# An earlier finish of the previous image in the sampling stage, and code vectors added by accumulating gathers

### What does this kernel compute?

```python
x = x + attention(gn(x))
x = x + deform_sample(gn(x))     # offsets by a 3x3 convolution, then bilinear sampling
x = x + branches(gn(x))          # grouped convolutions with batch norms
def quantise(x, embeddings):     # embeddings: 64 x 256
    dis = sum(x*x) + sum(e*e) - 2 * x @ e
    return take(e.T, argmin(dis))
x = x + quantise(gn(x))
```

### Which lines change?

In the sampling stage the output of the previous image's last chunk and its completion move from behind the fifth product and the second weighing to right behind the third product. In the quantiser ScalarE copies the transposed x3 from PSUM to the result buffer, and the gather is an accumulating indirect DMA that adds the code vectors to that buffer in SBUF; VectorE's additions and the code buffer go. TensorE's transposes of x3 move to an earlier place in the image. The store waits for the gathers' semaphores, ScalarE waits for the store of two images ago, and VectorE waits for the gathers of two images ago. SyncE's loop over the images is unrolled.

```diff
                         products(m, p, c, 2)
+                        if c == 0 and not start:
+                            output(m - 1, 1 - p, 3, None)
+                            complete(m - 1, 1 - p)
...
                         if c > 0:
                             output(m, p, c - 1, stored(i, p, first))
-                        elif not start:
-                            output(m - 1, 1 - p, 3, None)
-                            complete(m - 1, 1 - p)
...
-            def store(m, p):
+            def store(m, p, count):
+                for g in range(NG + 1):
+                    sp.wait_ge(s_code[p][g], 16 * (2 * GT if g else 1) * count)
...
-            pairs(sp, body2)
-            sp.wait_ge(s_add, (NG + 1) * B)
-            store(B - 1, 1)
+            for i in range(NP):
+                body2(i, i == 0, i == NP - 1)
+            store(B - 1, 1, NP)
...
-                    if n == 2:
-                        if not first:
-                            pe.wait_ge(s_add, 4 * (m - 1) + 3)
...
-                    if n in (6, 10, 11):
-                        g = {6: 0, 10: 1, 11: 2}[n]
-                        if not (first and g == 0):
-                            pe.wait_ge(s_add, 4 * m + g)
+                    if n in (0, 1, 4, 7):
+                        g = (0, 1, 4, 7).index(n) - 1
+                        if not (first and g < 1):
+                            pe.wait_ge(s_res, 4 * m + g)
...
+            def tokens(m, p, g):
+
+                act.wait_ge(s_xt, (NG + 1) * m + g + 2)
+                if g < 0:
+                    act.activation(res[0:64, p, 0, :], ps[0:64, 6, 0:C], ACT.Copy).then_inc(s_res, 1)
+                else:
+                    act.activation(res[:, p, 1 + 2 * GT * g:1 + 2 * GT * (g + 1), :], ps[:, 6 + (g + 1) % 2, :].rearrange("p (t c) -> p t c", c=C),
+                                   ACT.Copy).then_inc(s_res, 1)
+
             def body2(i, first, last):
                 for p in range(2):
                     m = 2 * i + p
+                    if not first:
+                        act.wait_ge(s_out[p], 64 * i)
+                    tokens(m, p, -1)
+                    tokens(m, p, 0)
                     if not last:
                         relu_again(m + 2, p, i + 2)
+                    tokens(m, p, 1)
+                    tokens(m, p, 2)
...
-                    if not first:
-                        pool.wait_ge(s_add, (NG + 1) * (m - 1))
                     for n in range(TILES):
                         pool.wait_ge(s_ix, TILES * m + n + 1)
...
-                        pool.indirect_dma_start(out=code[0:rows, p, n, :], out_offset=None, in_=A["emb_t"],
-                                                in_offset=bass.IndirectOffsetOnAxis(ap=index[0:rows, p, n, 0:1], axis=0)).then_inc(s_code[g], 16)
+                        pool.wait_ge(s_res, (NG + 1) * m + g + 1)
+                        pool.indirect_dma_start(out=res[0:rows, p, n, :], out_offset=None, in_=A["emb_t"],
+                                                in_offset=bass.IndirectOffsetOnAxis(ap=index[0:rows, p, n, 0:1], axis=0),
+                                                compute_op=ALU.add).then_inc(s_code[p][g], 16)
...
-            def output_rest(m, p, count):
...
-            def output(m, p, g):
...
+                    if not first:
+                        for g in range(NG + 1):
+                            dve.wait_ge(s_code[p][g], 16 * (2 * GT if g else 1) * i)
                     for n in range(5):
                         pick(m, p, n)
-                    if not (first and p == 0):
-                        output(m - 1, 1 - p, 2)
```

More of the change, by code:

```diff
@@ L1592, in quantise @@
         index = sb("index", [P, 2, TILES, 8], U32)
-        code = sb("code", [P, 2, TILES, C])
         res = sb("res", [P, 2, TILES, C])
@@ L1622, in quantise @@
         s_ix = sem("index_ready")
-        s_code = [sem(f"codes_loaded{g}") for g in range(NG + 1)]
+        s_code = [[sem(f"codes_added{p}{g}") for g in range(NG + 1)] for p in range(2)]
         s_xt = sem("x3_transposed")
-        s_add = sem("output_ready")
+        s_res = sem("x3_tokens_ready")
         s_out = [sem(f"output_stored{p}") for p in range(2)]
@@ L1695, in body2 @@
                     if not (first and p == 0):
-                        sp.wait_ge(s_add, (NG + 1) * m)
-                        store(m - 1, 1 - p)
+                        store(m - 1, 1 - p, i + p)
                     if not last:
@@ L1799, in _ @@
                     mm.then_inc(s_sc, 1)
-                    if n == 2:
-                        if not first:
-                            pe.wait_ge(s_add, 4 * (m - 1) + 3)
[L1804 to L1807, removed]
-                    if n in (6, 10, 11):
-                        g = {6: 0, 10: 1, 11: 2}[n]
-                        if not (first and g == 0):
-                            pe.wait_ge(s_add, 4 * m + g)
-                        for t in range(GT):
-                            mm = pe.transpose(ps[:, 6 + (g + 1) % 2, P * t:P * (t + 1)], x3[:, p, P * (GT * g + t):P * (GT * g + t + 1)], ident[:])
+                    if n in (0, 1, 4, 7):
[3 more added lines that the diff above has]
+                        if g < 0:
+                            for h in range(2):
+                                mm = pe.matmul(ps[32 * h:32 * h + 32, 6, 0:C], x3[C * h:C * h + C, p, FULL:HS],
+                                               ident[C * h:C * h + C, C * h:C * h + C], start=True, stop=True)
+                        else:
+                            for t in range(GT):
+                                mm = pe.transpose(ps[:, 6 + (g + 1) % 2, P * t:P * (t + 1)], x3[:, p, P * (GT * g + t):P * (GT * g + t + 1)], ident[:])
                         mm.then_inc(s_xt, 1)
@@ L2044, in body2 @@
                         pick(m, p, n)
-                    output_rest(m, p, None if first else i)
-                    output(m, p, 0)
                     if follows:
@@ L2058, in body2 @@
                     pick(m, p, 12)
-                    output(m, p, 1)
             for i in range(NP):
                 body2(i, i == 0, i == NP - 1)
-            output(B - 1, 1, 2)
 def laid_out(inputs):
```

### Where does the old version spend its time?

One profiled execution on the slowest core, in us unless ns is written; L12 is line 12 of the kernel. 1 busy time (PEld: TensorE's weight loads), 2 busy tenths in 40 slices (PEclk: granted clock), 3 DMA queues, 4 the chain that ended last, 5 costly groups with the idle time before them and its releaser, 6 DMA issues. The chain is left out here.

```text
span 6903.6 us, 240594 instructions
## 1 busy us (share of the span) xinstructions
PE 5670.0 (82%) x103779; PEld 3877.9 (56%) x103779; DVE 5010.6 (73%) x8502; ACT 3546.3 (51%) x5176; POOL 2702.1 (39%) x1572
## 2 busy tenths in 40 slices
PE   6888888888886888888888888887899968676666
PEld 4666666666664666666666666663555546333332
DVE  7888888888884777777777777788222245888887
ACT  5777777777775556655555566553323223111111
POOL 5766766676773111211121112110000000677777
PEclk9999999999998999999999999998999989666666
DMA  1101011011102232233223322327455455454544
GB/s 34 32 22 32 23 32 32 22 32 28 25 23 46 49 63 51 51 67 60 51 51 65 61 51 51 65 42 166 96 112 111 107 159 203 108 134 124 136 124 97
DMA packets 380025, 490.28 MB, mean 71 GB/s; under 512 B 295648, under 2 KB 331744, under 8 KB 360544
## 3 DMA queue, kind: packets, MB, share of 16 engines
q1 hardware_dynamic: 353376, 449.37, 28.0%
q0 software_dynamic: 25600, 25.74, 1.7%
HBM read 342.80 MB, written 132.11 MB: 69 GB/s over the span
## 5 line engine op out<-in xcount | busy, mean ns | idle before, releaser
L1890 POOL DMA_INDIRECT qu_code<-in_emb_t,qu_index x800 | 754.2, 943 | 1524.8 <-DVE qu_index L2016 1340.1
L781 PE MATMUL df_ps<-df_xc,df_wc 64*64 64x392 f32 x9216 | 915.7, 525 | 228.4 <-ACT df_u L928 145.8
L1095 DVE TENSOR_TENSOR df_terms<-df_dxy,df_wt 128x1568 f32<-128x1568 f32 x512 | 1059.0, 2078 | 3.6
L455 POOL TENSOR_TENSOR at_shifted<-at_score,at_smax 128x1568 f32<-128x1568 f32 x256 | 722.1, 2821 | 627.9 <-DVE at_smax L533 625.0
L1001 POOL TENSOR_TENSOR df_dy<-df_xd 128x600 f32<-128x600 f32 x64 | 177.3, 2770 | 1983.8 <-PE df_ps L811 1944.0
L300 PE MATMUL at_psR<-at_ident,at_prob 128*128 128x128 f32 x4096 | 583.2, 291 | 251.4 <-POOL at_prob L460 144.1
L781 PEld LDWEIGHTS df_ps<-df_xc,df_wc 64*64 64x64 f32 x9216 | 422.3, 142 | 629.0 <-issue 491.3
L460 POOL TENSOR_TENSOR at_prob<-at_prob,at_rsum 128x1568 f32<-128x1568 f32 x256 | 732.7, 2862 | 1.1 <-DVE at_rsum L541 1.1
L300 PEld LDWEIGHTS at_psR<-at_ident,at_prob 128*128 128x128 f32 x4096 | 473.2, 148 | 323.7 <-ACT at_on L397 125.1
L912 ACT ACTIVATE df_u<-df_ps,df_bc 64x84 f32<-64x84 f32 (+3 forms) x768 | 259.2, 337 | 759.4 <-PE df_ps L781 598.6
L810 PE MATMUL df_ps<-df_terms,df_minus 64*64 64x196 f32 x5120 | 582.8, 332 | 80.4 <-DVE df_rows L1104 49.9
(11 more groups left out here) (259 smaller groups left out, 13064.3 us busy)
## 6 DMA issues: line engine op xcount, KB each, us to landing
qu_z<-z SPq DMA_DIRECT2D x64, 1568.0 KB, 6.6
df_ahead<-x SPq DMA_DIRECT2D x64, 826.0 KB, 16.2
df_raw<-x SPq DMA_DIRECT2D x64, 826.0 KB, 11.3
br_x<-x SPq DMA_DIRECT2D x128, 392.0 KB, 5.5
z<-br_z SPq DMA_DIRECT2D x256, 196.0 KB
x<-at_frame SPq DMA_DIRECT2D x16, 1740.5 KB
at_xtok<-in_x SPq DMA_DIRECT2D x32, 784.0 KB, 8.4
x<-df_x2o SPq DMA_DIRECT2D x64, 392.0 KB, 4.0
```

Source lines behind the costliest of these rows:

```text
L455: nc.gpsimd.tensor_tensor(shifted[:], score[:, n % 2], smax[:, n % 2].unsqueeze(2).to_broadcast([P, 32, TOK]), ALU.subtract).then_inc(s_su ...
L781: mm = pe.matmul(ps[out, k, 0:LC], wc[half, 3 * row + x, out], xc[half, y:y + RC, x:x + W], start=start, stop=stop)
L1095: dve.tensor_tensor(terms[:, (5 * c + j) % 4].rearrange("p t (y x) -> p t y x", x=W), taps, wt[:, c % 2, 1].rearrange("p t (y x) -> p t y ...
L1890: pool.indirect_dma_start(out=code[0:rows, p, n, :], out_offset=None, in_=A["emb_t"], in_offset=bass.IndirectOffsetOnAxis(ap=index[0:rows, ...
```

### How long did it take before?

| what | value |
|---|---|
| median of runs | 6887.76 us |
| profiled execution, its span | 6905.38 us, 6903.6 us |
| busy over the span: TensorE, VectorE, ScalarE, GpSimd | 5670.0, 5010.6, 3546.3, 2702.1 us |
| gathers: number, first and last start | 800, 5897.3 and 6894.2 us |
| 6500 to 6600 us: TensorE, VectorE, GpSimd busy | 69.39, 86.56, 75.56 us |
| 2600 to 5000 us: TensorE, VectorE, GpSimd busy | 2093.13, 1759.00, 400.31 us |

### What happened to the run time?

Run time went up by 6.5%.

The kernel takes 7335.67 us (median of 2 runs, 7332.28 to 7339.06) against 6887.76 us: a ratio of 1.065, with a 95% interval of 1.0627 to 1.0673. It is slower by 448 us.

The account below looks back on a forecast made before the run. The prediction took GpSimd's gathers to set the quantiser's pace and waits between engines to limit the sampling stage. It summed 6888 - 46 (sampling order) + 24 (dearer gathers and second wait) = 6866 us, range 6800 to 7090.

Parts of the forecast that it names:

- GpSimd sets the pace of the quantiser: Quantiser: gathers follow each other every 1.25 us, 0.94 work and 0.30 between; 800 make 998 us, about this part's length.
- VectorE's relief: Quantiser: VectorE loses four additions per image but was already ahead of GpSimd, so that alone buys nothing.
- The second wait of each gather: Quantiser, on GpSimd: allowed 0.03 us per gather, within the 24 us slower allowed together with the accumulation.
- the new waits on stored buffers: Quantiser: the new waits on code and stored buffers have an image of slack, about 31 us.
- the price of the accumulating form: Quantiser gathers on GpSimd: price nearly all fixed, so accumulation adds little, 0.03 us each; with the second wait 24 us slower.
- A dearer preparation on GpSimd: Quantiser gathers, strongest way to a slower kernel: 0.3 us more each, 7082 us; slower by over 2% had chance 0.25.
- the gain of the sampling order: Sampling stage: statistics come some 4.5 us earlier, the last two products later; 31 x 1.5 = 46 us won.
- 1.5 us per image: Sampling stage: row sums end near 3245.8 instead of 3243.2, convolution began at 3247.26; some 1.5 of 3.9 us won.

### Why was the prediction wrong?

The main cause: an indirect DMA that accumulates takes GpSimd 1.54 us to prepare, where the plain one takes 0.94. GpSimd issues 800 of them back to back and sets the end of the quantiser, so its stretch grew from 996.9 to 1474.6 us, by 477.7 us. Adding the accumulation alone to the kernel before gave 7369.3 us (one run) against 6910.6, with the same 1.545 us per gather; taking it alone out of the changed kernel gave 6898.5 us, with 0.945 us per gather.

- That GpSimd sets the pace of the quantiser was right. The gap between gathers is 0.30 us before and after.
- That VectorE's relief buys nothing there was right: with all the rewiring but plain gathers the stretch was 997.3 us against 996.9. The second wait of each gather and the new waits on stored buffers didn't delay GpSimd either, though in the changed kernel VectorE sat idle 462.7 us for the gathers of two images ago.
- The step that failed is the price of the accumulating form. The forecast read 0.91 us for 64 rows and 0.94 us for 128 as "nearly all fixed" and allowed 0.03 us more per gather; it measured 0.60. The slope of one form says how that form grows with rows, and nothing of the fixed part of another. The accumulating form took 1.34 us for 32 rows (in a run with every gather cut to 32 rows), 1.42 for 64 and 1.545 for 128, about 2 ns per row instead of 0.5. Drawn on to no rows at all, an estimate from these durations, the plain form keeps 0.88 us and the accumulating one about 1.3: some 0.4 us of the 0.60 don't depend on the rows. What GpSimd does in this time no run shows.
- That the DMA engines hold GpSimd back was another possible cause, and the runs speak against it: the very first gather, with none before it, already took 1.56 us, and gathers of 32 rows took 1.34 us although the DMA engines spent less time on them than on the plain gathers of the kernel before (1.2% of the span against 1.7%).
- A dearer preparation on GpSimd was named in the forecast as the way to a slower kernel, but with 0.3 us per gather and 7082 us; it was twice that, 0.60 x 800 = 480 us. The only evidence on its size was the slope of the plain form, so the range should have reached well past it.
- A second, smaller step failed too: the gain of the sampling order, which finishes the previous image before the fourth product, was sized at 46 us. The kernel before with this order alone took 9 us less, with an interval that holds zero (ratio 0.998 to 1.001). The first part of the mechanism was right: ScalarE got the statistics earlier and TensorE's 139.7 us of waits for ScalarE vanished. But VectorE's weighing behind the delayed fourth product came later as well, and TensorE's waits for weighings grew from 48.7 to 164.1 us, its other waits by some 11. All its waits in the stage fell from 286.8 to 273.8 us, by 13.
- The forecast let 1.5 us per image be won, for 31 images, and its own figures don't give that. It delayed the products by 3.3 us and the row sums that need them only by 2.6 (3243.2 to 3245.8 us), with no row for the difference. With 3.3 us the row sums end at 3246.5, which leaves 0.8 us before the convolution's old start at 3247.26, or 24 us for 31 images. In one image traced in the kernel before and with the new order alone, the time from the chunk's first product to the convolution went from 22.4 us (3224.89 to 3247.26) to 21.35 (3230.38 to 3251.73), by 1.0 us.
- The forecast also took an earlier convolution for a shorter stage. In the image traced, the first 48 matmuls of the convolution ended even 2.8 us earlier, counted from the chunk's first product, as they took 4.13 us instead of 5.88. But from the first output of the stage to the last three kernels with the new order took 2398.4, 2401.8 and 2404.9 us, and two with the old order 2406.4 and 2403.1; the changed kernel's 2378.4 us came in no other run. What sets the length of an image instead stays open.
- Slow matmuls behind a wait were left out as well. With the new order, behind a wait of 3.81 us in the row sums, TensorE's granted clock was 0.51 from 3246.5 to 3250 us, near the lower of its two levels (1.2 and 2.4 GHz), and 1.00, the upper one, in the 2 us behind it. In the kernel before, behind a wait of 3.91 us ahead of the convolution, it was 0.62 from 3247 to 3251 us. So the slow stretch only moved from the convolution into the row sums.
- The 50 us by which the changed kernel's profiled run reached its first gather earlier are not shown to come from the change, and their cause stays open. Of these, 10.0 us were there at the first output of the sampling stage (2255.2 against 2265.2 us), ahead of all that the new order moves, and 28 more came in that stage (2378.4 us long instead of 2406.4). Two kernels with the same code up to the gathers, one with plain gathers and one with gathers of 32 rows, reached the first at 5886.8 and 5897.0 us, the kernel before at 5897.3 us. With the sampling order alone it began at 5889.0 us, and the time of the kernel before itself varied by 46 us over 19 runs.

By the profile the sum is 6888 + 478 - 9 = 7357 us; 7336 was measured, 21 us less, inside that variation.

The Trainium skill, in Perfetto Trace Analysis, "DMA Instruction — SWDGE (GPSIMD)", says that the profiled interval of a DMA that GpSimd prepares ends when the last of its processors has generated its descriptors, and not when the data has moved. The traces agree: an accumulating gather's interval is 1.54 us, and its data land 3.1 us after its issue (median). So the interval is a price of GpSimd, and work for the DMA engines isn't in it.

The Trainium skill also says, in Collectives: The Full Stack, "The bandwidth ceiling: the fold count and why AG ≠ RS ≠ AR", that the reduce step of a ReduceScatter emits two read descriptors per chunk, where the copy step of an AllGather emits one. No run here shows descriptors. What the profile shows is packets: 32 per plain gather (25600 / 800), and on average 141 per accumulating one (113152 / 800).

### What carries over to other kernels?

Before work is moved into a DMA, look at which engine prepares that DMA and whether it sets the pace: here the add cost VectorE 65.7 us in 96 instructions (and 32 smaller ones) that didn't set the end, and taking it away cost 478 us on GpSimd, which did. When an operation takes another form, its fixed part has to be measured; a slope of the old form can't stand for it. When an order is changed to end a wait, follow what the moved work now stands in front of, and take the gain from the length of the stage and not from the wait that went.

### What did the hardware show?

- An accumulating gather of 128 rows of 256 bytes costs GpSimd 1.545 us and a plain one 0.944 us; the durations are the same in two kernels with different destinations (1422/1545/1571 ns).
- Plain gathers move in 32 packets each on average (25600 / 800). Accumulating gathers of 32 rows move in 48 each (38400 / 800), and the mix of 128 and 64 rows in 113152; both fit 16 packets more than rows, as 768 x 144 + 32 x 80 = 113152. The share of the DMA engines' time on that queue rose from 1.7% to 4.1% of the span for the same bytes; GpSimd's preparation set the pace all the same.
- The 0.30 us between two gathers didn't change with a second semaphore wait in front of each.
